# Expert tiles of a mixture-of-experts block: turning the product tile by DMA instead of by TensorE

## The diff under test

In the expert stage, `hid` is split into its halves before it is turned: ScalarE copies the high half from SBUF and VectorE subtracts, both into `hid_s`, which lies by token rows. A transposing DMA on SyncE's queue turns `hid_s` from SBUF to SBUF into `hid_x`, 128 x 1024 float16 values. Both have two buffers, laid over the weight stage, which is free by then. The down product of tile k comes after the up products of tile k + 2, and so does `expert_y` on ScalarE. `slot_meta` is loaded on ScalarE's queue, two tiles ahead, and the row loads on SyncE's queue no longer wait for an add. The shared expert keeps its transposes on TensorE, and the adds on GpSimd are not touched.

```diff
+        turning = stage[:].rearrange("p k n -> p (k n)").bitcast(F16).rearrange("p (k n) -> p k n", k=4)
+        hid_s = [turning[:, k] for k in range(2)]
+        hid_x = [turning[:, 2 + k].rearrange("p (c s) -> p c s", s=P) for k in range(2)]
...
             def load_rows(k, u, i):
                 wait_from(sp, up2, TT + k - 3)
+                sp.sem_inc(turn_order, 1)
                 sp.dma_start_transpose(slot_xt[:, u], slots_h[at(P * k, P), 0:2 * D]).then_inc(slot_xt_in[u], 16)
-                wait_from(sp, added, 16 * (k - 3))
-                sp.dma_start(slot_meta[:, u], slots[at(P * k, P), D:ROW // 2]).then_inc(slot_meta_in[u], 16)
+
+            def turn_hid(k, u):
+                sp.wait_ge(hid_lo, TT + k + 1)
+                sp.sem_inc(turn_order, 1)
+                if not isinstance(k, int) or k > 1:
+                    sp.wait_ge(down_done, TT + k - 1)
+                sp.sem_inc(turn_order, 1)
+                sp.dma_start_transpose(hid_x[u % 2], hid_s[u % 2]).then_inc(hid_turned[u % 2], 16)
...
+            def turn_and_load(k, u, i):
+                turn_hid(k, u)
+                load_rows(k + 4, u, i + 1)
...
+            def load_meta(k, u):
+                act.dma_start(slot_meta[:, u], slots[at(P * k, P), D:ROW // 2]).then_inc(slot_meta_in[u], 16)
+
+            def expert_y(k, u, i, ahead=True):
...
                 wait_from(act, added, 16 * (k - 1))
                 nc.scalar.activation(y[:, u % 2], ps[:, 5, 0:D], ACT.Copy,
                                      scale=slot_meta[:, u, 0:E].bitcast(F32)[:, at(e)]).then_inc(ye_ready, 1)
+                if ahead:
+                    load_meta(k + 2, (u + 2) % 4)
...
+            def split_high(k, u, i):
+                act.wait_ge(hid_ready, TT + k + 1)
+                if not isinstance(k, int) or k > 1:
+                    act.wait_ge(hid_turned[u % 2], 32 * i + 16 * (u // 2))
+                nc.scalar.activation(hid_s[u % 2][:, 0:HID], hid[:], ACT.Copy).then_inc(hid_hi, 1)
+
             def expert_step(k, u, i):
                 gate_silu(TT + k, u % 2)
-                if not isinstance(k, int) or k > 0:
-                    expert_y(k - 1, (u - 1) % 4, i if u else i - 1)
-                hid_high(TT + k, u % 2)
+                split_high(k, u, i)
+                if not isinstance(k, int) or k > 1:
+                    expert_y(k - 2, (u - 2) % 4, i if u > 1 else i - 1, True)
...
+            def split_low(k, u):
+                dve.wait_ge(hid_hi, TT + k + 1)
+                nc.vector.tensor_tensor(hid_s[u % 2][:, HID:2 * HID], hid[:], hid_s[u % 2][:, 0:HID],
+                                        ALU.subtract).then_inc(hid_lo, 1)
...
+            def down_expert(k, u, i, piece):
+                pe.wait_ge(hid_turned[u % 2], 32 * i + 16 * (u // 2) + 16)
+                wait_from(pe, ye_ready, k)
+                down(TT + k, piece, hid_x[u % 2].rearrange("p c s -> p (c s)"))
...
             def expert_step(k, u, i):
...
-                    down(TT + k - 1, 1 - u % 2, before)
-                turn_hid(TT + k, u % 2)
+                    down_expert(k - 2, (u - 2) % 4, i if u > 1 else i - 1, pieces_of((u - 2) % 4))
```

More of the change, by code:

```diff
@@ L278, in flamingo_block @@
         slot_meta_in = [sem(f"slot_meta_in{u}") for u in range(4)]
+        hid_turned = [sem(f"hid_turned{u}") for u in range(2)]
+        turn_order = sem("turn_order")
         piece_hi, piece_lo = sem("piece_hi"), sem("piece_lo")
@@ L387, in _ @@
                 store_shared(n, n % 2)
-            looped(sp, 4, 4, NT - 3, load_rows)
-            for k in range(NT - 3, NT):
-                load_rows(k, k % 4, k // 4)
+            def turn_and_load(k, u, i):
+                turn_hid(k, u)
+                load_rows(k + 4, u, i + 1)
+            for k in range(4):
+                turn_and_load(k, k, 0)
+            looped(sp, 4, 4, NT - 7, turn_and_load)
+            for k in range(NT - 7, NT - 4):
+                turn_and_load(k, k % 4, k // 4)
+            for k in range(NT - 4, NT):
+                turn_hid(k, k)
             sp.wait_ge(added, 16 * NT)
@@ L634, in hid_high @@
                 nc.scalar.activation(hid_t[:, 0], ps[:, 4], ACT.Copy).then_inc(hid_hi, 1)
-            def expert_y(k, u, i):
+            def load_meta(k, u):
+                act.dma_start(slot_meta[:, u], slots[at(P * k, P), D:ROW // 2]).then_inc(slot_meta_in[u], 16)
+            def expert_y(k, u, i, ahead=True):
                 e = act.value_load(tile_e[0:1, at(k)], min_val=0, max_val=E - 1)
@@ L665, in _ @@
             shared_step(TT - 1, 1, 0, False)
+            def split_high(k, u, i):
[3 more added lines that the diff above has]
+                nc.scalar.activation(hid_s[u % 2][:, 0:HID], hid[:], ACT.Copy).then_inc(hid_hi, 1)
             def expert_step(k, u, i):
                 gate_silu(TT + k, u % 2)
-                if not isinstance(k, int) or k > 0:
-                    expert_y(k - 1, (u - 1) % 4, i if u else i - 1)
-                hid_high(TT + k, u % 2)
+                split_high(k, u, i)
+                if not isinstance(k, int) or k > 1:
+                    expert_y(k - 2, (u - 2) % 4, i if u > 1 else i - 1, True)
+            act.wait_ge(piece_lo, PIECES)
+            act.wait_ge(scattered, 16 * (TOP * TT + PADS))
+            for k in range(2):
+                load_meta(k, k)
             for k in range(4):
@@ L677, in _ @@
                 expert_step(k, k % 4, k // 4)
-            expert_y(NT - 1, (NT - 1) % 4, (NT - 1) // 4)
+            for k in range(NT - 2, NT):
+                expert_y(k, k % 4, k // 4, False)
         @block.vector
@@ L1019, in routing_pads, with hid_product @@
                 nc.vector.tensor_copy(pad_slot[:], pad_f[:, 0]).then_inc(routed, 1)
-            def hid_product(n, p):
+            def hid_product(n, p, turned_by_pe=True):
                 dve.wait_ge(silu, n + 1)
                 dve.wait_ge(up2, n + 1)
-                wait_from(dve, hid_tr, n)
+                if turned_by_pe:
+                    wait_from(dve, hid_tr, n)
+                else:
+                    dve.wait_ge(hid_lo, n)
                 nc.vector.tensor_tensor(hid[:], act_g[:], ps[:, 2 + p], ALU.mult).then_inc(hid_ready, 1)
@@ L1063, in _ @@
             shared_step(TT - 1, 1, (TT - 1) // 2, False)
+            def split_low(k, u):
+                dve.wait_ge(hid_hi, TT + k + 1)
+                nc.vector.tensor_tensor(hid_s[u % 2][:, HID:2 * HID], hid[:], hid_s[u % 2][:, 0:HID],
+                                        ALU.subtract).then_inc(hid_lo, 1)
             def expert_step(k, u, i):
-                hid_product(TT + k, u % 2)
+                hid_product(TT + k, u % 2, isinstance(k, int) and k == 0)
+                split_low(k, u)
                 if isinstance(k, int) and k == 0:
                     shared_y(TT - 1, 1, (TT - 1) // 2)
-                hid_low(TT + k, u % 2)
             for k in range(4):
@@ L1255, in up, with down @@
                     last.then_inc(done, 1)
-            def down(n, p, piece):
-                pe.wait_ge(hid_lo, n + 1)
+            def down(n, piece, h_t):
                 terms = [(c, a, g) for c in range(KH) for a, g in SPLIT]
@@ L1261, in down, with down_shared @@
                     w = w16[:, at(piece + 2), g, D * c:D * (c + 1)].rearrange("p o n -> p (o n)")
-                    last = nc.tensor.matmul(ps[:, 5, 0:D], hid_t[:, a, P * c:P * (c + 1)], w,
+                    last = nc.tensor.matmul(ps[:, 5, 0:D], h_t[:, HID * a + P * c:HID * a + P * (c + 1)], w,
                                             start=k == 0, stop=k == len(terms) - 1)
                 last.then_inc(down_done, 1)
+            def down_shared(n):
+                pe.wait_ge(hid_lo, n + 1)
+                down(n, 0, hid_t[:].rearrange("p a n -> p (a n)"))
+            def down_expert(k, u, i, piece):
+                pe.wait_ge(hid_turned[u % 2], 32 * i + 16 * (u // 2) + 16)
+                wait_from(pe, ye_ready, k)
+                down(TT + k, piece, hid_x[u % 2].rearrange("p c s -> p (c s)"))
             def turn_hid(n, p):
@@ L1286, in shared_step @@
                     wait_from(pe, y_ready, n - 1)
-                    down(n - 1, 1 - p, 0)
+                    down_shared(n - 1)
                 turn_hid(n, p)
@@ L1311, in expert_step @@
             def expert_step(k, u, i):
[L1312 to L1315, removed]
+                up_expert(k, u, i, pieces_of(u))
+                if not isinstance(k, int) or k < NT - 1:
                     load_expert(k + 1, (u + 1) % 4)
-                if first:
+                if isinstance(k, int) and k == 0:
                     pe.wait_ge(y_ready, TT - 1)
-                    down(TT - 1, 1, 0)
-                else:
-                    if isinstance(k, int) and k == 1:
+                    down_shared(TT - 1)
+                elif not isinstance(k, int) or k > 1:
+                    if isinstance(k, int) and k == 2:
                         pe.wait_ge(y_ready, TT)
```

(10 more changed lines are left out.)

## What the kernel has to compute

```python
def swiglu(x, w1, w2, w3):                 # w1, w2: 256 x 512, w3: 512 x 256
    h = x @ w1
    return h * sigmoid(h) * (x @ w2) @ w3

x  = x + tanh(g_xattn) * attention(layernorm(x), ctx)
z  = layernorm(x)
w  = softmax over the 2 best of 8 of (z @ gate_w), 0 elsewhere
y  = sum over e of swiglu(z, ew1[e], ew2[e], ew3[e]) * w[:, e] + swiglu(z, sw1, sw2, sw3)
x  = x + tanh(g_ffn) * y
```

## Baseline

| | |
|---|---|
| median of 3 runs (lowest to highest) | 792.12 us (790.66 to 792.47) |
| the profiled execution: its own time, its span | 790.81 us, 788.9 us |
| TensorE busy (matmuls) | 694.2 us, 88% of the span |
| VectorE, ScalarE, GpSimd busy | 443.7 us, 351.5 us, 366.7 us |
| 500 to 580 us, inside the expert stage: TensorE busy, granted clock, DMA share | 76.99 of 80 us, 1.00, 0.40 |
| the 71 adds: their issue on GpSimd, from issue to landing | 1.55 us, 3.8 us |

### Its profile

How to read it: one execution, slowest core, us unless ns; L and a number is a source line. 1 busy time by engine, 2 the same in 40 slices (tenths; PEclk the granted TensorE clock), 3 DMA queues, 4 the chain that set the end, 5 groups by cost and what they waited for, 6 DMA issues and landing times. The chain is left out here.

```text
span 788.9 us, 19945 instructions
## 1 busy us (share of the span) xinstructions
PE 694.2 (88%) x5778; PEld 439.1 (56%) x5779; DVE 443.7 (56%) x984; ACT 351.5 (45%) x588; POOL 366.7 (46%) x303
## 2 busy tenths in 40 slices
PE   0682999999996399999999999999999999999992
PEld 0571555555553375666666666665656566656651
DVE  5895489999999876976664433332323223233220
ACT  0562556565553596555654333333333333333330
POOL 7441567777776400177777333333333333333332
PEclk9995555555555558999999999999999999999997
DMA  7897133333240102476763334333433344344332
GB/s 224 267 302 180 44 84 84 82 82 71 64 125 1 55 0 67 137 256 220 247 243 126 118 48 64 56 55 55 66 57 55 55 63 60 55 61 62 55 56 27
DMA packets 130669, 79.43 MB, mean 101 GB/s; under 512 B 55520, under 2 KB 123360, under 8 KB 130640
## 3 DMA queue, kind: packets, MB, share of 16 engines
q1 hardware_dynamic: 99184, 50.03, 24.7%
q0 software_dynamic: 14064, 20.45, 13.8%
q10 hardware_dynamic: 17392, 8.58, 3.8%
HBM read 36.30 MB, written 33.42 MB: 88 GB/s over the span
## 5 line engine op out<-in xcount | busy, mean ns | idle before, releaser
L510 POOL DMA_INDIRECT out_dram<-y,slot_meta x71 | 110.0, 1549 | 231.2 <-ACT y L643 141.3
L1253 PE MATMUL ps<-w,slot_xt 128*128 x852 | 195.6, 379 | 9.9 <-DMA slot_xt<-slots 9.9
L1031 DVE TENSOR_TENSOR hid_t<-ps,hid_t 128x512 f16<-128x512 f32 x103 | 71.2, 691 | 165.5 <-ACT hid_t L634 165.4
L1262 PE MATMUL ps<-w,hid_t 128*128 (+1 forms) x1236 | 152.0, 273 | 4.5 <-DVE hid_t L1031 3.9
L1262 PEld LDWEIGHTS ps<-w,hid_t 128*128 128x128 f16 x1236 | 118.4, 98 | 36.5 <-issue 10.8
L1253 PEld LDWEIGHTS ps<-w,slot_xt 128*128 128x128 f16 x852 | 83.3, 98 | 96.6 <-issue 13.3
L445 POOL TENSOR_TENSOR c<-cmat,c 128x768 f16<-128x768 f32 x64 | 105.2, 1645 | 65.9 <-ACT c L576 65.9
L1027 DVE TENSOR_TENSOR hid<-act_g,ps 128x512 f32<-128x512 f32 x103 | 70.6, 686 | 82.6 <-PE ps L1253 81.3
L643 ACT ACTIVATE y<-ps,slot_meta 128x256 f32<-128x256 f32 x71 | 33.7, 474 | 186.7 <-DMA out_dram<-y,slot_meta 151.6
L491 POOL DMA_INDIRECT slots<-xr,slot_i x64 | 73.7, 1152 | 79.8 <-DVE slot_i L997 60.6
L1253 PE MATMUL ps<-w,xt 128*128 128x512 f16 x384 | 89.8, 384 | 0.8 <-ACT xt L624 0.8
(11 more groups left out here) (181 smaller groups left out, 868.0 us busy)
## 6 DMA issues: line engine op xcount, KB each, us to landing
stage<-in_L_ffn_ew_dram SPq DMA_DIRECT2D x24, 512.0 KB, 3.5
qk_split<-split ACTq DMA_DIRECT2D x16, 512.0 KB, 5.1
qs<-qk_split SPq DMA_DIRECT2D x48, 128.0 KB
ks<-qk_split SPq DMA_DIRECT2D x48, 128.0 KB
xs<-in_x_dram SPq DMA_DIRECT2D x16, 256.0 KB, 3.6
c_raw<-in_ctx_dram SPq DMA_DIRECT2D x16, 256.0 KB, 5.6
out_dram<-y SPq DMA_DIRECT2D x32, 128.0 KB
stage<-in_L_ffn_sw_dram SPq DMA_DIRECT2D x3, 512.0 KB, 4.0
```

Of the source, the lines that this page charges most:

```text
L510: nc.gpsimd.indirect_dma_start(out=out, out_offset=bass.IndirectOffsetOnAxis(ap=slot_meta[:, u, E:E + 1], axis=0), in_=y[:, u % 2], in_off ...
L1031: nc.vector.tensor_tensor(hid_t[:, 1], ps[:, 4], hid_t[:, 0], ALU.subtract).then_inc(hid_lo, 1)
L1253: last = nc.tensor.matmul(ps[:, 2 * m + p], x_t[:, D * a + P * c:D * a + P * (c + 1)], w, start=k == 0, stop=k == len(terms) - 1)
L1262: last = nc.tensor.matmul(ps[:, 5, 0:D], hid_t[:, a, P * c:P * (c + 1)], w, start=k == 0, stop=k == len(terms) - 1)
```

## A guess before measuring

The prediction took the serial chain of scatter-adds, not TensorE, to bound the expert stage. To 792.1 us it added 2 us for a later first add and 3.5 us for slower steps, giving 798 us, range 785 to 815.

## Measured

The kernel now needs 0.66% more time.

The changed kernel takes 797.44 us (median of 4 runs, 796.41 to 797.83) beside 792.3 us of the kernel before on the same chip: a ratio of 1.0066 with a 95% interval of 1.0049 to 1.0084, 5.1 us slower. The forecast was 798 us.

A forecast was written before the change was run, and what follows sets the result against it.

The forecast's parts named there:

- The adds, not TensorE, bound the stage: Expert stage: serial scatter-adds set the pace, 4.64 us a step over 70 steps; TensorE needs only 4.34 us a tile.
- Taking 31 us of transposes off TensorE only widens its slack: TensorE in the expert stage: four transposes removed, 0.44 us a tile, leaving the serial adds as they are.
- The first add comes about 2 us later: Stage start: 2.59 us more up products and 0.6 us of unhidden transfer, less the transposes, 0.44 us twice.
- 0.6 us of transfer not hidden: Before the first add: the part of the new product-tile transfer left exposed, 0.6 us within the 2 us delay.
- The new transfer costs 0.05 us a step, 3.5 us in all: Add steps: the doubled transfer shares DMA engines with the adds, 0.05 us more a step, 3.5 us in all.
- Overlap with the row loads costs 0.15 us a step before the change: Add steps before the change: 4.64 us over the stage against 4.49 in the drain, so overlap costs about 0.15 us.
- Freeing the row loads from waiting for adds changes nothing: Row transposes on load: no longer waiting for adds gains nothing, as that wait does not end last.
- The way to the other side: Expert stage: freed transfers miss the adds, every step takes 4.49 us, total 784 us; chance of faster 0.20.

## Looking back

### Why the prediction was right

The main cause of the outcome is the serial chain of scatter-adds in the expert stage, which the change does not shorten. GpSimd issues each add when the one before has landed, 71 times; the 70 steps took 324.53 us before and 327.04 us after (4.64 and 4.67 us each), and the first add came 3.21 us later. The sum of the two differences, 5.72 us, is the difference of the two profiled spans, 788.9 and 794.6 us.

The mechanism was right; that 798 lies within 1 us of the 797.44 measured is in part luck. In the sum, the later first add was put at 2 us and the steps at 3.5 us more; they came out as 3.21 and 2.51 us in the traces, and the two errors nearly cancel.

**The adds, not TensorE, bound the stage: right, and shown.** With the four transposes left out of the kernel before, and nothing in their place, it took 794.4 us against 792.0. With two adds in flight, where the rows are known to be distinct, the kernel before fell to 772.3 us.

**Taking 31 us of transposes off TensorE only widens its slack: right.** In the changed kernel TensorE waits instead, 36.0 us in all, for PSUM that is emptied after an add has landed. The gain is real but hidden. With two adds in flight in both kernels the changed one takes 746.2 us against 772.3: 26.1 us come out once the chain is broken, and TensorE then needs 3.90 us a tile instead of 4.39.

**The first add comes about 2 us later: right in kind, low by 1 us.** It was 3.21 us in the two traces, 0.22 of them ahead of the stage (its first up product starts at 447.76 us instead of 447.54). That part is within the scatter: in traces of kernels that do the same work up to there, the stage starts anywhere from 446.25 to 450.04 us. The time from its first up product to the first add is steadier, 9.93 to 9.94 us in five kernels with the order of the kernel before; in the changed kernel it is 12.92 us, 2.99 us more. Most of that is the order of the work: with the turn left out it was still 12.44 us. So 0.48 us go with the turn, where the prediction had 0.6 us of transfer not hidden, a term that it took from no row. Of the 2.99 us, 2.36 lie ahead of the first down product, which starts 9.29 us into the stage instead of 6.93, and 0.63 between its start and its scaling on ScalarE. There ScalarE now comes from the split of a later tile, while before it stood waiting longer; that this makes the 0.63 us was not tested.

**The new transfer costs 0.05 us a step, 3.5 us in all: the sum nearly right, its form wrong.** Leaving the turn out of the changed kernel gave 792.9 us, so the turn costs 4.5 us by the medians. In the traces the steps hold 3.22 us of it (327.04 against 323.82), but not evenly: the median step is 4.58 us with the turn and 4.57 without, and the first four steps alone make 1.46 us (20.68 against 19.22). At the start of the stage TensorE is not yet tied to the adds, and the turns start at any point of an add. From the timeline of the changed kernel:

```profile
470.42 1.55 POOL L532 DMA_INDIRECT out_dram<-y,slot_meta  x1 [3.09 <-DMA out_dram<-y,slot_meta]
472.10 1.40 SPq L395 DMA_TRANSPOSE stage<-stage  x1
...
475.60 1.67 POOL L532 DMA_INDIRECT out_dram<-y,slot_meta  x1 [3.63 <-DMA out_dram<-y,slot_meta]
476.01 1.24 SPq L395 DMA_TRANSPOSE stage<-stage  x1
...
481.36 1.55 POOL L532 DMA_INDIRECT out_dram<-y,slot_meta  x1 [4.09 <-ACT y L668]
```

A turn 1.68 us after an add's issue goes with a step of 5.18 us, and one 0.41 us after it with 5.76 us. Not all of their length is the turn's: with the turn left out the same two steps took 4.89 and 5.14 us, and the cause of that was not looked for. Once the stage has settled the turns start about 3 us after an issue, when most of that add's 3.8 us are over, and the steps are mostly 4.5 to 4.6 us. That the place can make the cost was shown by moving it: with the turn held back by about 1.6 us, the row load behind it moved along and nothing added, the kernel took 837.4 us, and an add landed after 4.6 us instead of 3.8.

The Trainium skill, "DMA: Bandwidth & Descriptors", section "Queues, rings and completion order", has each DMA engine take packets in turn from the queues that have work for it. By that rule transfers of SyncE and GpSimd delay each other where both have packets waiting. The traces agree in part: adds land after 4.6 us instead of 3.8 with the turn held back. But in the kernel before a row load, which lands after 2.6 us, mostly starts with an add, and all row loads together cost only 0.06 us a step, so that two transfers are in flight at once does not set the price. The taking in turn itself is seen in no trace here.

**Overlap with the row loads costs 0.15 us a step before the change: wrong in size.** It was read from the steps of the drain, the last adds, beside which no row load runs: 4.49 us against a mean of 4.64. Without the row loads the kernel before took 787.5 us against 791.8, which is 0.06 us a step. A further 0.04 us comes from three steps of 5.4 to 5.6 us, which are in the mean and not in the drain.

**Freeing the row loads from waiting for adds changes nothing: wrong for this part alone, without effect in the whole.** The kernel before with the row data (gates and row numbers) loaded on ScalarE's queue, and so without that wait, was slower, 801.3 us; with the wait put back it took 790.5 us. The wait had no price of its own, but it kept the row loads close to an add's landing and the next issue, where they hardly disturb the adds (3.8 us to landing); without it they started 1.5 us after an issue at the median, and the adds landed after 4.0 us. In the changed kernel the row loads stay close to the issues without this wait, from 1.39 us ahead of one to 0.43 us after it (520 to 740 us), since they come behind a turn that follows the adds through PSUM and the down products.

**The way to the other side, by which the freed transfers miss the adds and every step takes 4.49 us (784 us): it did not come.** The row loads still start with the adds, the median step is 4.58 us, and even with no row loads at all the kernel before gained only 4.3 us.

### What to carry to other kernels

Before moving work off a busy engine, look for a chain of transfers that each wait for the last to land, and price the change by that chain; here 31 us of TensorE's work bought nothing until the chain was broken, and 26 us after. A semaphore wait that holds nobody up can still set at which point of another transfer, on which the end depends, its own transfer starts: without one such wait the kernel before took 801.3 us, with it 790.5. When a transfer is added beside such a chain, read where in the other's life it starts, not only the share of the DMA engines.

### What the runs showed of the hardware that was not expected

- The same transfers, started about 1.6 us later, lengthened each indirect add from 3.8 to 4.6 us to landing and the kernel by 40.0 us (797.44 to 837.44), at a DMA share of 0.59 from 500 to 740 us, lower than the 0.71 of the changed kernel.
- A second turn of the same size cost 33.6 us where the first cost 4.5; the DMA share went from 0.71 to 0.95, and the adds landed after 4.3 us instead of 3.8.
- A row load that starts with an add and lands after 2.6 us hardly delays it (0.06 us a step), while row loads that start 1.5 us later at the median cost 9.5 us in all. Which part of an add's 3.8 us another transfer disturbs was not tried further.
- Three steps of the chain are about 1 us longer in the kernel before, those after the 18th, 34th and 60th add (5.59, 5.61 and 5.43 us), and the same three are long in the changed kernel (5.62, 5.76 and 5.26 us) and in every other kernel run here (5.21 to 6.84 us). What makes them was not tried.
